# DLRM tower on one core: the last picked embedding table serves tiles 1 to 3 only, and its matmuls move behind the first tile's products

## Chip, cores and metric

One of the eight cores of a Trainium2 chip runs the program. The metric is the device time of one execution in microseconds (us), lower is better; the median of several runs counts.

## What is computed

For each of 512 samples: 26 embedding rows of 128 values are looked up, all inner products among them and with the sample's dense row are formed, and a three-layer perceptron is applied.

```python
e = stack([tbl_f[ids[:, f]] for f in range(26)], axis=1)      # 512 x 26 x 128, float32
sd = einsum('bfd,bd->bf', e, dense)                           # dense with each row
ss = einsum('bfd,bgd->bfg', e, e)                             # row with row
pairs = ss[:, iu, ju]                                         # upper triangle, 325 values
h = concatenate([dense, sd, pairs, dense], axis=1)            # 607 columns
h = maximum(h @ W_top1 + b_top1, 0)                           # 607 x 512
h = maximum(h @ W_top2 + b_top2, 0)                           # 512 x 256
y = h @ W_top3                                                # 256 x 1
```

The tables have 1000, 1250, 12500 or 125000 rows.

## The kernel before

**Tiles.** The 512 samples are four tiles t = 0 to 3 of 128 samples. "Vector v" is the dense row for v = 0 and the row of table v - 1 for v = 1 to 26. All vectors of all tiles are to end in `vecsT`, transposed (the 128 values of a row down the partitions, then tile, sample, vector).

**Two ways to a row.** 18 of the 26 tables are gathered: GpSimd (POOL, lines 299 to 308) issues one indirect DMA for each table and tile, 72 in all, tile after tile, into three slots of `vecs`; each tile's 19 vectors (the dense one and 18 gathered) form six groups g of 4, 4, 4, 4, 2 and 1, of which group 0 holds the dense vector and so only 3 gathers, and each group has a semaphore of its own. TensorE transposes a group (L512) into one of the two banks of `tp` (even groups bank 0, emptied by VectorE; odd groups bank 1, emptied by ScalarE; L320 to L327), and waits ahead of each group for its gathers to land and for the bank to be empty (lines 506 to 509). The other 8 tables, `picks` (seven of 1000 rows, one of 1250), are picked by matmul: SyncE loads the whole table, and a one-hot matrix of the wanted rows (125 partitions x 8 or 10 columns r x 512 samples) is multiplied with it, for all four tiles at once. float32 is kept by splitting the table into a high part `tab_hi` and a rest `tab_lo`.

**A picked table u, engine by engine.** TensorE spreads the ids over the partitions twice, into two banks of `gram` (`wanted_dve` L584, `wanted_act` L587), passes the high part through PSUM for the subtraction (`passed`, the other two banks of `gram`, L595), multiplies the high part (L611) and the low part (L620) into bank u % 2 of `mlp`. VectorE makes 6 or 7 of the one-hot columns (L389) and the low part (L393); ScalarE makes 2 or 3 columns (L458 Abs, L462 Relu), the high part (L450), and copies the result to its place in `vecsT` (`place`, L468). The eight tables follow each other from the start to about 56 us; TensorE does tile 0's transposes between them (`SETUP_GROUPS`, line 199, says after which table).

**Then the tiles.** `products(t)` on TensorE (L524) multiplies each sample's vectors with each other into the four banks of `gram`, in three parts (matmuls 0 to 12, 12 to 24 and 24 to 32, bounds `M1`, `M2`), with transposes of the next tile between the parts. `products(t)` on VectorE and ScalarE (L339, one half each, 16 copies + 16 copies) then copies `gram` into `Z`; the next tile's products wait for both halves. Layer 1 is `layer1_dense` (L537, dense rows by `Wda`, the sum of the two weight blocks of the dense rows, L401) and `layer1_pairs` (L545, from `Z`), then layer2 (L555) and layer3 (L562). `idle` (L569) issues matmuls whose result nobody uses. The order of every engine's work is written out by hand: VectorE lines 371 to 429, ScalarE 438 to 498, TensorE 572 to 673. `Z[1]` lies in `Wdb`, so L401 must come before the second tile's copies. `h1` and `h2` are not used before layer 1 and 2 of the first tile.

Of the kernel before, what the change touches and what calls it, by code (L numbers as in the profile page):

```python
# [11 lines left out]
P = 128  # L12
# [3 lines left out]
def dlrm_tower_kernel(nc, dense, ids, tables, W1, b1, W2, b2, W3, out):  # L16
# [69 lines left out]
    with ExitStack() as ctx:  # L86
# [68 lines left out]
        ids_spread_dve = sem("ids_spread_dve")  # L155
        ids_spread_act = sem("ids_spread_act")
        hi_passed = sem("hi_passed")
        apart_ready = sem("apart_ready")
# [39 lines left out]

        SETUP_GROUPS = [[], [], [0, 1], [2], [3], [4], [5]] + [[]] * (NPK - 7)

# [86 lines left out]
        @block.gpsimd  # L287
        def _(pool):
            nc.gpsimd.memset(ident[:], 0.0).then_inc(ident_zero, 1)
            for n in row_no:  # L290
                nc.gpsimd.iota(row_no[n][:], [[1, n]], base=0, channel_multiplier=n,
                               allow_small_or_imprecise_dtypes=True).then_inc(row_no_ready, 1)
                nc.gpsimd.iota(row_neg[n][:], [[-1, n]], base=0, channel_multiplier=-n,
                               allow_small_or_imprecise_dtypes=True).then_inc(row_no_ready, 1)
            pool.wait_ge(ident_zero, 1)
            nc.gpsimd.affine_select(out=ident[:], in_=ident[:], compare_op=ALU.not_equal, fill=1.0, base=0,
                                    pattern=[[-1, P]], channel_multiplier=1).then_inc(ident_ready, 1)
            pool.wait_ge(ids_all_loaded, 16)
            for t in range(NT):
                for g, vs in enumerate(GROUPS):  # L300
                    if t >= SLOTS:

                        pool.wait_ge(tp_full[g % 2], GPE * (t - SLOTS) + g // 2 + 1)
                    for v in vs:
                        if v:
                            nc.gpsimd.indirect_dma_start(  # L306
                                vecs[:, t % SLOTS, AT[v], :], None, tables[v - 1],
                                bass.IndirectOffsetOnAxis(ids_all[:, t, v - 1:v], 0)).then_inc(gathered[t][g], 16)

        def copy_out(e, eng, copy, relu):  # L310


            def transposes(t, groups):
                for g in groups:
# [7 lines left out]
                    for n, v0, nv in runs(GROUPS[g]):  # L322
                        last = copy(vecsT[:, t, :, v0:v0 + nv],  # L323
# [8 lines left out]
            def products(t):  # L332
                eng.wait_ge(gram_full, t + 1)

                def fill(j, k, n_rows, c0):
# [29 lines left out]
        def _(dve):  # L365
# [17 lines left out]
            dve.wait_ge(row_no_ready, 2 * len(row_no))  # L383
            for u in range(NPK):
                dve.wait_ge(ids_spread_dve, u + 1)
                if u >= 2:
                    dve.wait_ge(selected, u - 1)
                for r in range(RS[u] - ON_ACT[u]):
                    nc.vector.tensor_scalar(onehot[:, u % 2, r, :], wanted_dve, row_no[RS[u]][0:KP, r:r + 1],  # L389
                                            None, ALU.is_equal).then_inc(onehot_dve, 1)  # L390
                for n, (r, r1) in enumerate(CHUNKS[u]):
                    dve.wait_ge(hi_passed, chunks(u) + n + 1)
                    nc.vector.tensor_tensor(tab_lo[:, u % 2, r:r1], table[:, u % TB, r:r1],  # L393
                                            passed[(chunks(u) + n) % 2][:, 0:r1 - r], ALU.subtract).then_inc(lo_ready, 1)
# [37 lines left out]
        def _(act):  # L432
# [19 lines left out]
            def one_hot(u):  # L452
                if u >= 2:
                    act.wait_ge(selected, u - 1)
                act.wait_ge(ids_spread_act, u + 1)
                rs = range(RS[u] - ON_ACT[u], RS[u])
                for r in rs:
                    nc.scalar.activation(onehot[:, u % 2, r, :], wanted_act, ACT.Abs,  # L458
                                         bias=row_neg[RS[u]][0:KP, r:r + 1]).then_inc(apart_ready, 1)
                for n, r in enumerate(rs):  # L460
                    act.wait_ge(apart_ready, made(u, True) + n + 1)
                    nc.scalar.activation(onehot[:, u % 2, r, :], onehot[:, u % 2, r, :].bitcast(F32), ACT.Relu,  # L462
                                         bias=1.0, scale=-1.0).then_inc(onehot_act, 1)

            def place(u):

                act.wait_ge(selected, u + 1)
                nc.scalar.copy(vecsT[:, :, :, picks[u]],  # L468
                               mlp[:, u % 2, :].rearrange("d (t b) -> d t b", b=P)).then_inc(placed, 1)

            high_part(0)
            for u in range(NPK):
                one_hot(u)
                if u + 1 < NPK:
                    high_part(u + 1)
# [25 lines left out]
        def _(pe):  # L501
            def transposes(t, groups):
                for g in groups:
# [3 lines left out]
                    if g == 0:  # L507
                        pe.wait_ge(dense_loaded, 16)
                    pe.wait_ge(gathered[t][g], 16 * (len(GROUPS[g]) - (g == 0)))
                    for n, v in enumerate(GROUPS[g]):  # L510
                        src = vecs[:, t % SLOTS, AT[v], :] if v else dense_sb[:, t, :]
                        last = nc.tensor.transpose(tp[:, e, n * P:(n + 1) * P], src, ident[:])  # L512
# [66 lines left out]
            def spread(u):  # L579

                one = ident_r[0:F, picks[u] - 1:picks[u]].to_broadcast([F, KP])
                if u:
                    pe.wait_ge(onehot_dve, made(u, False))
                nc.tensor.matmul(wanted_dve, one, idsT[:], start=True, stop=True).then_inc(ids_spread_dve, 1)  # L584
                if u:
# [11 lines left out]

            spread(0)
            for u in range(NPK):
                if u >= 2:  # L600
                    pe.wait_ge(placed, u - 1)
                pe.wait_ge(hi_ready, u + 1)
                for n in range(2):
                    pass_high(u, n)
                for r in range(RS[u]):
# [3 lines left out]
                    else:  # L609
                        pe.wait_ge(onehot_act, made(u, True) + n + 1)  # L610
                    nc.tensor.matmul(mlp[:, u % 2, :], tab_hi[:, u % 2, r, :], onehot[:, u % 2, r, :],  # L611
                                     start=(r == 0), stop=False)
                if u + 1 < NPK:
                    spread(u + 1)
                for n in range(2, len(CHUNKS[u])):
                    pass_high(u, n)
                for r in range(RS[u]):
                    if r % CH == 0:
                        pe.wait_ge(lo_ready, chunks(u) + r // CH + 1)
                    last = nc.tensor.matmul(mlp[:, u % 2, :], tab_lo[:, u % 2, r, :], onehot[:, u % 2, r, :],  # L620
                                            start=False, stop=(r == RS[u] - 1))
                last.then_inc(selected, 1)
                if u == 0:
                    pe.wait_ge(rows_loaded, 48)
# [72 lines left out]
```

## Time and profile before

| what | us |
|---|---|
| runs | 118.8, 118.86, 120.92 |
| median | 118.86 |
| profiled execution, its own time | 119.15 |
| its span, first to last instruction | 117.3 |
| outside the span | 1.85 |
| PE / DVE / ACT / POOL busy, share of the span | 91% / 68% / 57% / 59% |

PE is TensorE (PEld its weight loads), DVE VectorE, ACT ScalarE, POOL GpSimd, SP SyncE. "L524" is line 524 of the kernel. "Idle before" is the time in which an engine stood still ahead of an instruction, with what ended it; "issue" means that it waited for nothing that the profile shows.

### The profile page before, as it was taken

The page shows a single profiled execution, that of the slowest core. Times are in us where ns is not written, and L with a number is a line of the kernel's source. Part 1 is how long each engine was busy: PE and PEld are TensorE (multiplying, and loading weights), DVE is VectorE, ACT ScalarE, POOL GpSimd, SP SyncE. Part 2 cuts the span into 40 slices and gives each one's busy share as a digit, 9 for nine tenths or more (in the row PEclk, how much of TensorE's full clock was granted, in tenths as well). Part 3 has the DMA queues.
Part 4 walks back from the last instruction along what each step waited for, and adds up shares of the span by engine and source line. Part 5 has one row for each costly group of instructions (what it writes and reads, how often), then busy time and mean ns, then how long its engine had stood idle before and what let it go on. Part 6 is the DMA issues. An engine that isn't in the chain of part 4 may idle for free.

```text
span 117.3 us, 2678 instructions
## 1 busy us (share of the span) xinstructions
PE 107.1 (91%) x1038; PEld 85.6 (73%) x1038; DVE 80.1 (68%) x188; ACT 66.3 (57%) x151; POOL 69.2 (59%) x82
## 2 busy tenths in 40 slices
PE   0779999999989999998799999979999989999992
PEld 0265658486745756665799988969899889998980
DVE  5596999998799999994435964795189413079221
ACT  7293859699863969571525933780188402178021
POOL 4776776776777777777777767767767400000000
PEclk9999999999999999999999999999999999999999
DMA  3999999998536522211211212212212100000000
GB/s 77 259 247 249 241 232 233 249 208 199 143 112 191 150 78 60 64 48 45 71 46 50 67 45 57 60 45 60 57 50 59 53 0 3 6 6 0 0 0 1
DMA packets 5079, 11.21 MB, mean 96 GB/s; under 512 B 1805, under 2 KB 2325, under 8 KB 5018
## 3 DMA queue, kind: packets, MB, share of 16 engines
q1 hardware_dynamic: 2762, 6.32, 21.7%
q0 software_dynamic: 2304, 4.72, 15.6%
q8 instruction: 8, 0.13, 0.5%
q14 instruction: 5, 0.04, 0.1%
HBM read 11.03 MB, written 0.00 MB: 94 GB/s over the span
## 4 chain that ended last, share of the span: by engine, by line
PE 57%; DVE 32%; issue 4%; DMA 3%; ACT 1%; SPq 1%; ACTq 0%
DVE onehot L389 16%; PE gram L524 14%; PE mlp L611 9%; DVE Wdb L339 8%; PE mlp L545 6%; PE tp L512 6%; PE mlp L555 5%; PE mlp L620 5%; DVE Z L339 4%; PE tp L545 3%; DMA table<-in_tbl_dram 3%; PE gram L595 2%; DVE tab_lo L393 2%; PE mlp L537 2%; PE gram L584 2%
## 5 line engine op out<-in xcount | busy, mean ns | idle before, releaser
L306 POOL DMA_INDIRECT vecs<-in_tbl_dram,ids_all x72 | 68.1, 946 | 22.8 <-issue 21.3
L389 DVE TENSOR_SCALAR onehot<-gram,row_no 125x512 fp32r<-125x512 f32 x49 | 32.9, 739 | 2.8 <-PE gram L584 2.8
L611 PE MATMUL mlp<-onehot,tab_hi 125*128 125x512 f32 x66 | 20.8, 440 | 1.0 <-DVE onehot L389 1.0
L611 PEld LDWEIGHTS mlp<-onehot,tab_hi 125*128 125x128 f32 x66 | 12.8, 203 | 7.7 <-DVE onehot L389 5.4
L524 PE MATMUL gram<-vecsT 128*64 128x54 f32 x512 | 17.0, 223 | 1.0 <-DVE Wdb L339 0.7
L524 PEld LDWEIGHTS gram<-vecsT 128*64 128x64 f32 x512 | 15.8, 138 | 2.7 <-issue 2.4
L620 PE MATMUL mlp<-onehot,tab_lo 125*128 125x512 f32 x66 | 17.2, 403 | 0.0
L458 ACT ACTIVATE onehot<-gram,row_neg 125x512 fp32r<-125x512 f32 x17 | 10.7, 685 | 9.4 <-PE gram L587 9.4
L620 PEld LDWEIGHTS mlp<-onehot,tab_lo 125*128 125x128 f32 x66 | 11.9, 188 | 4.4 <-DVE tab_lo L393 1.8
L323 DVE COPY vecsT<-tp 128x256 f32<-128x256 f32 (+1 forms) x24 | 9.2, 436 | 8.3 <-PE tp L512 8.2
L323 ACT COPY vecsT<-tp 128x128 f32<-128x128 f32 (+2 forms) x16 | 7.5, 523 | 11.3 <-PE tp L512 11.2
L339 DVE COPY Wdb<-gram 32x128 f32<-32x128 f32 (+3 forms) x32 | 9.0, 283 | 6.1 <-PE gram L524 5.6
L393 DVE TENSOR_TENSOR tab_lo<-table,gram 125x512 fp32r<-125x512 f32 (+1 forms) x17 | 10.6, 661 | 1.1 <-PE gram L595 1.1
L339 ACT COPY Wdb<-gram 32x128 f32<-32x128 f32 (+3 forms) x32 | 8.3, 258 | 4.3 <-PE gram L524 3.9
L512 PE MATMUL tp<-ident,vecs 128*128 128x128 f32 x72 | 10.5, 276 | 0.0
L450 ACT CAST tab_hi<-table 125x1024 fp32r<-125x1024 f32 (+1 forms) x8 | 8.6, 1073 | 3.4 <-DMA table<-in_tbl_dram 3.1
L339 ACT COPY Z<-gram 32x128 f32<-32x128 f32 (+3 forms) x32 | 8.3, 259 | 3.9 <-issue 2.8
L468 ACT COPY vecsT<-mlp 128x512 f32<-128x512 f32 x8 | 8.7, 1086 | 3.1 <-PE mlp L620 3.1
L339 DVE COPY Z<-gram 32x128 f32<-32x128 f32 (+3 forms) x32 | 9.0, 283 | 2.0 <-PE gram L524 0.8
L462 ACT ACTIVATE onehot<-onehot 125x512 fp32r<-125x512 f32 x17 | 9.7, 630 | 0.0
L512 PEld LDWEIGHTS tp<-ident,vecs 128*128 128x128 f32 x72 | 8.2, 141 | 0.8
L434 ACT ACTIVATE h<-mlp,cols 128x128 f32<-128x128 f32 x10 | 3.4, 366 | 8.6 <-PE mlp L555 6.8
(57 smaller groups left out, 109.0 us busy)
## 6 DMA issues: line engine op xcount, KB each, us to landing
table<-in_tbl_dram SPq DMA_DIRECT2D x7, 448.0 KB
vecs<-in_tbl_dram,ids_all POOLq DMA_INDIRECT x72, 3.5
table<-in_tbl_dram SPq DMA_DIRECT2D x1, 560.0 KB
W2s<-in_W_top_dram SPq DMA_DIRECT2D x1, 512.0 KB
Wz<-in_W_top_dram SPq DMA_DIRECT2D x25, 16.0 KB
table<-in_tbl_dram SPq DMA_DIRECT2D x7, 52.0 KB
dense_sb<-in_r_dense_features_dram SPq DMA_DIRECT2D x1, 256.0 KB, 5.6
Wda<-in_W_top_dram SPq DMA_DIRECT2D x1, 256.0 KB, 11.7
```

Of the source, the lines that this page charges most:

```text
L306: nc.gpsimd.indirect_dma_start(vecs[:, t % SLOTS, AT[v], :], None, tables[v - 1], bass.IndirectOffsetOnAxis(ids_all[:, t, v - 1:v], 0)).th ...
L323: last = copy(vecsT[:, t, :, v0:v0 + nv], bank[:, n * P:(n + nv) * P].rearrange("d (v b) -> d b v", v=nv))
L339: return copy(Z[t % 2][QUAD * k:QUAD * k + n_rows, :, NM * j:NM * (j + 1)], src[:, c:c + ZC, :])
L389: nc.vector.tensor_scalar(onehot[:, u % 2, r, :], wanted_dve, row_no[RS[u]][0:KP, r:r + 1], None, ALU.is_equal).then_inc(onehot_dve, 1)
L393: nc.vector.tensor_tensor(tab_lo[:, u % 2, r:r1], table[:, u % TB, r:r1], passed[(chunks(u) + n) % 2][:, 0:r1 - r], ALU.subtract).then_inc ...
L458: nc.scalar.activation(onehot[:, u % 2, r, :], wanted_act, ACT.Abs, bias=row_neg[RS[u]][0:KP, r:r + 1]).then_inc(apart_ready, 1)
L462: nc.scalar.activation(onehot[:, u % 2, r, :], onehot[:, u % 2, r, :].bitcast(F32), ACT.Relu, bias=1.0, scale=-1.0).then_inc(onehot_act, 1)
L512: last = nc.tensor.transpose(tp[:, e, n * P:(n + 1) * P], src, ident[:])
L524: last = nc.tensor.matmul(gram[CT * i:CT * (i + 1), m // MB, o:o + GC], vecsT[:, t, b:b + SM, :].rearrange("d b v -> d (b v)"), vecsT[:, t ...
L545: last = nc.tensor.matmul(l1_acc[t][n], Wz[:, g, n * P:(n + 1) * P], Z[t % 2][:, g, :], start=False, stop=(g == ZC - 1), skip_group_check= ...
L611: nc.tensor.matmul(mlp[:, u % 2, :], tab_hi[:, u % 2, r, :], onehot[:, u % 2, r, :], start=(r == 0), stop=False)
L620: last = nc.tensor.matmul(mlp[:, u % 2, :], tab_lo[:, u % 2, r, :], onehot[:, u % 2, r, :], start=False, stop=(r == RS[u] - 1))
```

## The change

The last picked table (index `LATE` = 7, vector 23) is picked for tiles 1 to 3 alone, 384 columns in place of 512. Tile 0 gathers its 128 rows: GpSimd issues one gather more, as the last of tile 0 (group 5, now two vectors), into `vecs_late`, which is `h2[:, 0, :]`. The table's ids come through one bank (`wanted_act`) and ScalarE copies them to SBUF (`wanted_late`, in `h1`), from where both engines make the one-hot columns. Its low part is made right behind the seventh table; its one-hot columns are made among tile 1's transposes; its 16 matmuls stand behind `products(0)` on TensorE, where `layer1_dense(0)` and the 12 rounds of `idle` stood, and `place(7)` stands behind `products(0)` on ScalarE. `layer1_dense(0)` moves behind `products(1)`, L401 behind tile 2's transposes on VectorE. Tile 0's groups 3, 4 and 5 are transposed a table or two earlier.

```diff
+    LATE = NPK - 1
+    def group(t, g):
+        return GROUPS[g] + picks[LATE:] if t == 0 and g == NG - 1 else GROUPS[g]
+        wanted_late = zeros[0:KP, P:B]
+        vecs_late = h2[:, 0, :]
-        SETUP_GROUPS = [[], [], [0, 1], [2], [3], [4], [5]] + [[]] * (NPK - 7)
+        SETUP_GROUPS = [[], [], [0, 1], [2, 3], [4, 5]] + [[]] * (LATE - 5)
 # GpSimd
-                    for v in vs:
+                    for v in group(t, g):
                         if v:
                             nc.gpsimd.indirect_dma_start(
-                                vecs[:, t % SLOTS, AT[v], :], None, tables[v - 1],
+                                vecs[:, t % SLOTS, AT[v], :] if v in AT else vecs_late, None, tables[v - 1],
 # VectorE
-            for u in range(NPK):
+            for u in range(LATE):
...
-            dve.wait_ge(wd_loaded, 32)
-            nc.vector.tensor_tensor(Wda[:], Wda[:], Wdb[:], ALU.add).then_inc(wd_ready, 1)
-            transposes(0, SETUP_GROUPS[NPK - 1])
+            transposes(0, SETUP_GROUPS[LATE - 1])
+            dve.wait_ge(selected, LATE - 1)
+            low_part(LATE)
+            def one_hot_late(first, last):
+                for r in range(first, last):
+                    nc.vector.tensor_scalar(onehot[:, LATE % 2, r, P:B], wanted_late, row_no[RS[LATE]][0:KP, r:r + 1],
+                                            None, ALU.is_equal).then_inc(onehot_dve, 1)
-            transposes(1, range(NG))
+            transposes(1, [0])
+            dve.wait_ge(wanted_late_ready, 1)
+            one_hot_late(0, 3)
+            transposes(1, [2])
+            one_hot_late(3, RS[LATE] - ON_ACT[LATE])
+            transposes(1, [4])
             products(0)
             transposes(2, range(NG))
+            dve.wait_ge(wd_loaded, 32)
+            nc.vector.tensor_tensor(Wda[:], Wda[:], Wdb[:], ALU.add).then_inc(wd_ready, 1)
             products(1)
 # ScalarE
-            place(NPK - 1)
-            transposes(0, SETUP_GROUPS[NPK - 1])
+            act.wait_ge(ids_spread_act, LATE + 1)
+            nc.scalar.copy(wanted_late, wanted_act[:, P:B]).then_inc(wanted_late_ready, 1)
+            place(LATE - 1)
+            transposes(0, SETUP_GROUPS[LATE - 1])
             act.wait_ge(cols_ready, 1)
-            transposes(1, range(NG))
+            transposes(1, [1])
+            act.wait_ge(wanted_late_ready, 1)
+            columns(LATE, wanted_late, P)
+            transposes(1, [3, 5])
             products(0)
+            place(LATE)
             transposes(2, range(NG))
 # TensorE
-            pe.wait_ge(wd_ready, 1)
-            pe.wait_ge(placed, NPK)
+            pe.wait_ge(hi_ready, LATE + 1)
+            for n in range(len(CHUNKS[LATE])):
+                pass_high(LATE, n)
             pe.wait_ge(pad_zeroed, 1)
             transposes(1, [0, 1])
+            pe.wait_ge(placed, LATE)
+            pe.wait_ge(wanted_late_ready, 1)
+            pe.wait_ge(lo_ready, chunks(NPK))
             products(0, 0, M1)
             transposes(1, [2, 3])
             products(0, M1, M2)
             transposes(1, [4, 5])
             products(0, M2, NM)
-            layer1_dense(0)
+            pick_high(LATE, P)
+            pick_low(LATE, P)
             transposes(2, [0, 1])
-            idle(mlp[:, 1, :], 12)
+            pe.wait_ge(placed, NPK)
             products(1, 0, M1)
             transposes(2, [2, 3])
             products(1, M1, M2)
             transposes(2, [4, 5])
             products(1, M2, NM)
+            pe.wait_ge(wd_ready, 1)
+            layer1_dense(0)
             pe.wait_ge(wz_loaded, 16 * len(wz_parts()))
             pe.wait_ge(w2_loaded, 16)
             layer1_pairs(0, range(N1T))
```

`pick_high` and `pick_low` are the loops of L611 and L620 as functions with a first column; the loop over the tables runs to `LATE` in place of `NPK`.

## Rows read from the trace of the kernel before

**Rows 1.** The page: groups of instructions on POOL and VectorE, busy and mean, idle before.
```profile
L306 POOL DMA_INDIRECT vecs<-in_tbl_dram,ids_all x72 | 68.1, 946 | 22.8 <-issue 21.3
L389 DVE TENSOR_SCALAR onehot<-gram,row_no 125x512 fp32r<-125x512 f32 x49 | 32.9, 739 | 2.8 <-PE gram L584 2.8
```
**Rows 2.** The chain that ended last, 48 to 79 us: start, length, what.
```profile
48.41 4.01 DVE onehot L389 x6
...
52.46 0.96 PE mlp L611 x3
53.42 1.84 PE mlp L620 x8
55.26 1.15 issue
56.41 1.06 PE tp L512 x8
...
63.18 0.28 DVE Z L339
...
68.05 1.61 PE gram L524 x48
...
78.69 1.61 PE gram L524 x48
```
**Rows 3.** The timeline, 50 to 68 us: start, length, instructions, idle before.
```profile
50.48 0.70 PE L595 MATMUL gram<-tab_hi,ident_r 125*125 125x512 f32 x2
52.33 1.27 DVE L393 TENSOR_TENSOR tab_lo<-table,gram 125x512 fp32r<-125x512 f32 x2
55.30 1.01 ACT L468 COPY vecsT<-mlp 128x512 f32<-128x512 f32 x1 [3.09 <-PE mlp L620]
63.18 4.34 ACT L339 COPY Z<-gram 32x128 f32<-32x128 f32 x16 [0.67 <-PE gram L524]
64.93 2.84 PE L569 MATMUL mlp<-ident 128*128 128x128 f32 x24
```
**Rows 4.** The timeline of POOL, first gathers and the last of tile 2.
```profile
2.83 1.10 POOL L306 DMA_INDIRECT vecs<-in_tbl_dram,ids_all  x1 [1.17 <-DMA ids_all<-in_ids_dram]
4.23 0.95 POOL L306 DMA_INDIRECT vecs<-in_tbl_dram,ids_all  x1 [0.30 <-issue]
5.48 0.94 POOL L306 DMA_INDIRECT vecs<-in_tbl_dram,ids_all  x1 [0.30 <-issue]
...
69.17 0.95 POOL L306 DMA_INDIRECT vecs<-in_tbl_dram,ids_all  x1 [0.30 <-issue]
```
**Rows 5.** The gathers issued between 65 and 70 us: time to landing.
```profile
DMA to landing us min/median/max: 2.4/2.5/2.5
```
**Rows 6.** The timeline of weight loads, 71.5 to 80 us.
```profile
72.15 0.31 PEld L512 LDWEIGHTS tp<-ident,vecs 128*128 128x128 f32 x3
72.63 1.01 PEld L524 LDWEIGHTS gram<-vecsT 128*64 128x64 f32 x32 [0.17 <-issue]
73.70 3.65 PEld L545 LDWEIGHTS mlp<-Z,Wz 128*128 128x128 f32 x32
77.38 0.36 PEld L512 LDWEIGHTS tp<-ident,vecs 128*128 128x128 f32 x3
78.66 1.51 PEld L524 LDWEIGHTS gram<-vecsT 128*64 128x64 f32 x48 [0.92 <-issue]
```
**Rows 7.** The timeline: the moved part of layer 1, tile 3's last gather and transposes.
```profile
63.06 0.97 PEld L537 LDWEIGHTS mlp<-denseT,Wda 128*128 128x128 f32 x8
91.64 0.94 POOL L306 DMA_INDIRECT vecs<-in_tbl_dram,ids_all  x1 [0.30 <-issue]
97.07 0.36 PEld L512 LDWEIGHTS tp<-ident,vecs 128*128 128x128 f32 x3
```
**Rows 8.** The timeline of TensorE at the start: the same two passes, early and later.
```profile
6.52 1.21 PE L595 MATMUL gram<-tab_hi,ident_r 125*125 125x512 f32 x2 [0.59 <-ACT tab_hi L450]
14.24 0.72 PE L595 MATMUL gram<-tab_hi,ident_r 125*125 125x512 f32 x2
```
**Rows 9.** Busy time by stretch: PE, PEld, DVE, ACT, POOL, granted clock, DMA share, GB/s.
```profile
0.00:12.00 12.00, 7.70 (x18) 4.22 (x18) 8.34 (x17) 6.91 (x11) 8.12 (x18) 1.00 0.84 210
```
**Rows 10.** The timeline of VectorE at the start.
```profile
2.84 0.78 DVE L379 COPY Wz<-h 128x512 f32<-128x512 f32 x2
```

More of the change, by code:

```diff
@@ L321, in transposes @@
                              bank[:, 0:P].rearrange("d (m j) -> d j m", j=GS))
-                    for n, v0, nv in runs(GROUPS[g]):
+                    for n, v0, nv in runs(group(t, g)):
                         last = copy(vecsT[:, t, :, v0:v0 + nv],
@@ L333, in products @@
                 eng.wait_ge(gram_full, t + 1)
+                if t == 1:
+                    eng.wait_ge(wd_ready, 1)
                 def fill(j, k, n_rows, c0):
@@ L383, in _, with low_part @@
             dve.wait_ge(row_no_ready, 2 * len(row_no))
-            for u in range(NPK):
+            def low_part(u):
+                for n, (r, r1) in enumerate(CHUNKS[u]):
+                    dve.wait_ge(hi_passed, chunks(u) + n + 1)
+                    nc.vector.tensor_tensor(tab_lo[:, u % 2, r:r1], table[:, u % TB, r:r1],
+                                            passed[(chunks(u) + n) % 2][:, 0:r1 - r], ALU.subtract).then_inc(lo_ready, 1)
+            for u in range(LATE):
                 dve.wait_ge(ids_spread_dve, u + 1)
@@ L390, in _ @@
                                             None, ALU.is_equal).then_inc(onehot_dve, 1)
[L391 to L394, printed above, removed]
+                low_part(u)
                 if u == 1:
@@ L455, in one_hot, with columns @@
                 act.wait_ge(ids_spread_act, u + 1)
+                columns(u, wanted_act, 0)
+            def columns(u, wanted, b0):
                 rs = range(RS[u] - ON_ACT[u], RS[u])
                 for r in rs:
-                    nc.scalar.activation(onehot[:, u % 2, r, :], wanted_act, ACT.Abs,
+                    nc.scalar.activation(onehot[:, u % 2, r, b0:B], wanted, ACT.Abs,
                                          bias=row_neg[RS[u]][0:KP, r:r + 1]).then_inc(apart_ready, 1)
@@ L467, in place @@
                 act.wait_ge(selected, u + 1)
-                nc.scalar.copy(vecsT[:, :, :, picks[u]],
-                               mlp[:, u % 2, :].rearrange("d (t b) -> d t b", b=P)).then_inc(placed, 1)
+                t0 = 1 if u == LATE else 0
+                nc.scalar.copy(vecsT[:, t0:NT, :, picks[u]],
+                               mlp[:, u % 2, t0 * P:B].rearrange("d (t b) -> d t b", b=P)).then_inc(placed, 1)
             high_part(0)
-            for u in range(NPK):
+            for u in range(LATE):
                 one_hot(u)
-                if u + 1 < NPK:
-                    high_part(u + 1)
+                high_part(u + 1)
                 if u >= 1:
@@ L508, in transposes @@
                         pe.wait_ge(dense_loaded, 16)
-                    pe.wait_ge(gathered[t][g], 16 * (len(GROUPS[g]) - (g == 0)))
-                    for n, v in enumerate(GROUPS[g]):
-                        src = vecs[:, t % SLOTS, AT[v], :] if v else dense_sb[:, t, :]
+                    pe.wait_ge(gathered[t][g], 16 * (len(group(t, g)) - (g == 0)))
+                    for n, v in enumerate(group(t, g)):
+                        src = vecs[:, t % SLOTS, AT[v], :] if v in AT else vecs_late if v else dense_sb[:, t, :]
                         last = nc.tensor.transpose(tp[:, e, n * P:(n + 1) * P], src, ident[:])
@@ L583, in spread @@
                     pe.wait_ge(onehot_dve, made(u, False))
-                nc.tensor.matmul(wanted_dve, one, idsT[:], start=True, stop=True).then_inc(ids_spread_dve, 1)
+                if u != LATE:
+                    nc.tensor.matmul(wanted_dve, one, idsT[:], start=True, stop=True).then_inc(ids_spread_dve, 1)
                 if u:
@@ L596, in pass_high, with pick_high @@
                                  start=True, stop=True).then_inc(hi_passed, 1)
[L598 to L604, printed above, removed]
+            def pick_high(u, b0):
                 for r in range(RS[u]):
@@ L610, in _, with pick_low @@
                         pe.wait_ge(onehot_act, made(u, True) + n + 1)
-                    nc.tensor.matmul(mlp[:, u % 2, :], tab_hi[:, u % 2, r, :], onehot[:, u % 2, r, :],
+                    nc.tensor.matmul(mlp[:, u % 2, b0:B], tab_hi[:, u % 2, r, :], onehot[:, u % 2, r, b0:B],
                                      start=(r == 0), stop=False)
[L613 to L616, printed above, removed]
+            def pick_low(u, b0):
                 for r in range(RS[u]):
@@ L619, in _ @@
                         pe.wait_ge(lo_ready, chunks(u) + r // CH + 1)
-                    last = nc.tensor.matmul(mlp[:, u % 2, :], tab_lo[:, u % 2, r, :], onehot[:, u % 2, r, :],
+                    last = nc.tensor.matmul(mlp[:, u % 2, b0:B], tab_lo[:, u % 2, r, :], onehot[:, u % 2, r, b0:B],
                                             start=False, stop=(r == RS[u] - 1))
                 last.then_inc(selected, 1)
+            spread(0)
+            for u in range(LATE):
+                if u >= 2:
+                    pe.wait_ge(placed, u - 1)
+                pe.wait_ge(hi_ready, u + 1)
+                for n in range(2):
+                    pass_high(u, n)
+                pick_high(u, 0)
+                spread(u + 1)
+                for n in range(2, len(CHUNKS[u])):
+                    pass_high(u, n)
+                pick_low(u, 0)
                 if u == 0:
```

5 lines of the change are left out of this document (3 added, 2 removed).

## The prediction, written before the changed kernel ran

> **What bounds the kernel now.** I read the page first, then the chain that ended last, then the timeline of each stretch that the change touches. The page shows TensorE busy for 91% of the span, and GpSimd with one gather after another, 0.946 us each [rows 1]. The chain [rows 2] says what the end hangs on. Up to 52.4 us it is mostly VectorE's one-hot columns, six of about 0.67 us for each picked table; then the eighth table's matmuls, 0.96 + 1.84 us; then 1.15 us named "issue". That one is a wait: ScalarE's copy of the result, 1.01 us from 55.30 [rows 3], and TensorE starts at 56.41. Tile 1's transposes and the products of tile 0 follow to 63.16, the copies into Z from 63.18 to 67.96 (16 of about 0.29 us), tile 1's products from 68.05, and tile 2's products from 78.69.
>
> The number that decides is on no chain. GpSimd's gathers are a clock of their own. The first three start at 2.83, 4.23 and 5.48, the last of tile 2 at 69.17 [rows 4] and the last of tile 3 at 91.64 [rows 7]. Counting from zero, gather n starts at 4.23 + 1.2486 (n - 1): 0.945 us for itself and 0.30 us between two, whatever the other engines do. Tile 2's gathers are n = 36 to 53. A gather lands 2.5 us after its start [rows 5], so the last one of tile 2 lands at 71.65. TensorE loads that vector for its transpose as the third of the three from 72.15, at about 72.3 [rows 6]. So before the change there are only some 0.7 us between the landing and the use.
>
> **The change part by part.**
>
> The eighth table leaves the path. Tables 0 to 6 cost what they cost. Tile 0's groups 3 to 5 are transposed earlier (7 transposes and one more for vector 23, 0.12 us each): beside VectorE's one-hot columns, for which TensorE waits there anyway, so nothing; if that cover were gone, 0.5 us in one place. The first spread of ids (L584) for the eighth table goes too. The two passes for table 7 end, as now, at about 51.1 (0.70 us from 50.48 [rows 3]), and its low part (1.27 us for two pieces) ends at about 52.0 in place of 53.6, because no six one-hot columns stand ahead of it. Tile 1's first transposes start at about 51.1 in place of 56.41, end at 52.1, and `products(0)` starts there: `place(6)`, 1.0 to 1.1 us from 50.4, is done at 51.5, and the ScalarE copy of the ids, bounded by its 0.7 us for 512 columns, is behind it. From there VectorE has three copies of group 0 (1.45 us), six one-hot columns of 384 (1.9 us if they run at the pace of the SBUF-to-SBUF copies, 0.39 us for 512 columns [rows 10]; 3.2 us if they run as from PSUM) and two more sets of copies (0.92 and 0.42). It is ready between 56.8 and 58.0; ScalarE with four operations of some 0.47 us and its copies at 57.1. `products(0)` on TensorE takes 6.7 us as now and ends at 57.8. So the copies into Z start at 57.8, not 63.18: 5.4 us gained.
>
> Behind `products(0)` TensorE has 16 matmuls of 384 columns, bounded by 0.21 us of weight load each, 3.4 us to 61.2, and tile 2's first transposes to 62.3 (gathered, see below, by 59.1). VectorE's copies end at 62.6, ScalarE's (4.34 [rows 3]) at 62.2, but the new `place(7)` of 0.8 us, scaled from 1.01 for 512, stands behind them: 63.0. `products(1)` starts at 63.05 in place of 68.05. Up to here the change has gained 5.0 us.
>
> Then the gathers take it back. Tile 0 has one gather more, so every later gather is 1.25 us later. Tile 2's are now n = 37 to 54. Its groups have landed at 54.1, 59.1, 64.1, 69.1, 71.6 and 72.9 (last starts 51.7, 56.7, 61.7, 66.7, 69.2 and 70.4, plus 2.5). TensorE comes to group 3 at about 65.2 and waits, in order, until 69.1: 3.9 us. Nothing can pass it, as its queue holds `products(1)`, layer 1 and all later tiles. It does group 3 and the second part of the products by 71.2, waits for group 4 to 71.6 and for group 5 to 72.95 with 0.05 us to wake. Its last transpose loads at 72.95 in place of 72.35: **+0.6 us** against before. The 5 us are all gone in two waits for gathers.
>
> Behind `products(1)` stands `layer1_dense(0)`, 0.97 us [rows 7]. Before, TensorE ran weight loads from 73.70 to 77.74 and then stood still for 0.92 us, until the second copies were done [rows 6]. Now it has 4.04 + 0.97 + 0.17 us of switching = 5.2 us, against 4.96 from 73.70 to 78.66: **+0.2 us**. L401 (0.68 us) lies in VectorE's wait for the late gather: nothing; with that cover gone it would stand right ahead of the copies and cost up to 0.7 us. From `products(2)` on, everything is as before, 0.8 us later. Tile 3's groups have room: its last gather now starts at 92.9 and lands at 95.3, its transposes stand at 97.07 [rows 7] + 0.8.
>
> The sum: 0.6 + 0.2 = 0.8 us on a profiled execution of 119.15 us, so 119.95. That execution lies 0.29 us above the median of 118.86, so on the median's scale I forecast **119.65 us**. About 2% is what a measurement of this kernel can tell from no change.
>
> Two costs have no row of their own. The first is the gathers' pace while VectorE makes its six columns from SBUF. The row nearest to it: the first gather ran while VectorE copied SBUF to SBUF (two in 0.78 us [rows 10]), took 1.10 us in place of 0.945, and the next came 1.40 us later and not 1.25 [rows 4]. That is 0.15 us for two such instructions, or only what a first gather costs. Bounds: 0 and, if each of the six held GpSimd for its full length of 0.3 us, 1.9 us. I take 0, because the row is the very first gather and cannot tell the two causes apart; at its rate six would cost 0.45. The Trainium skill ("SBUF — State Buffer", section "Who interferes with whom") says that a VectorE `tensor_scalar` in a two-port mode and GpSimd lock each other out for the whole instruction. By that rule the delay goes onto the now deciding gathers, and it is a rival below.
>
> The second is TensorE's pace behind a long wait. No row of before has one of 3.9 us; the longest is the 1.15 us above, and the 3.1 us between the first transposes of tile 2 and `products(1)` are filled by 2.84 us of unused matmuls [rows 3], which this change removes. At the start, after a standstill, two passes took 1.21 us that later take 0.72 [rows 8], though the granted clock reads 1.00, its 2.4 GHz level, in the stretch [rows 9]; so the row of the clock does not show this state and the durations do. The Trainium skill ("TensorE: Matmul & The Clock Gate", section "Loop structure matters more than you think") says that a TensorE which waits for a DMA between matmuls runs its next ones at the low clock. Bounds: 0, and for the worst case all TensorE work from 72.95 up to `products(2)` at half pace: 1.1 + 5.0 us more. I take 0 for the forecast.
>
> **The rivals.**
>
> A. *Slow matmuls behind the wait for group 3.* For it: 3.9 us without a matmul at 65.2 and 1.8 more by 72.9, and the early rows [rows 8]. Against it: TensorE is full until 65.2, and between 69.1 and 71.6 there are 0.4 us to spare plus 1.3 us to 72.95, in which it may recover unseen. It decides if the slow state lasts beyond 72.95. Each microsecond of work in it there costs up to a microsecond, as TensorE and VectorE are level up to `products(2)`. With two such microseconds: 119.65 + 2.0 = 121.65, slower by over 2%; if it is gone by about 74 us, 120.3.
>
> B. *The late one-hot columns hold up the gathers.* At the row's rate 0.45 us: 120.1; at the bound 1.9 us: 121.5. The starts of GpSimd between 52 and 58 us would be more than 1.25 us apart.
>
> C. *The gathers don't bind.* If the gather added to tile 0 were free, tile 2's last would land at 71.65 and be used 0.6 us earlier than before: 118.4 us. If tile 2's gathers did not matter at all, TensorE would reach tile 3's last transpose early and wait there until 95.35 in place of 97.3: 2 us gained, 116.9. Even that is within 2%. Nothing speaks for it: 71 steps of GpSimd have one length.
>
> D. *The full 5 us stay*, 113.9. That needs gathers that come at the time of use; the steps of 1.2486 us exclude it.
>
> **How the numbers follow.** Forecast 0.60 (own range 119.0 to 120.2). A 0.24, about half of it above 121.2. B alone 0.08. C 0.07. D 0.01. The range reaches from 118.5 (the free gather of C, or scatter of the runs) to 121.7 (A with 2 us). Faster by over 2% (below 116.5): 0.02. Slower by over 2% (above 121.2): 0.13, from A and the end of B. Within 2%: 0.85.
>
> **What would show it.** Right: Z copies of tile 0 start near 57.8 and `products(1)` near 63.05; 73 gathers, starts 1.25 us apart; TensorE idle for 3.5 to 4 us near 65 us, released by a gather, and again until about 72.9; tile 2's products near 79.5; layer 1's dense part behind `products(1)`. Wrong: matmuls or weight loads of tile 1's products at twice 0.03 us a piece (A); gaps over 0.30 us between gathers at 52 to 58 us (B); a landing other than 2.5 us after the start; tile 0's products later than 52.5 us, which would only shorten the wait; any wait at tile 3's gathers.

## The result, and the profile after

The changed kernel took 120.69 us (median of four runs: 121.21, 120.17, 121.48, 120.15), the kernel before 119.03 in the same comparison. The ratio is 1.0133, 95% interval 1.0074 to 1.0192: slower by 1.3%, where 119.65 was forecast in a range of 118.5 to 121.7. Later comparisons ran on other chips, where the median of the kernel before was up to 120.95 with disturbed runs in it; ratios leave those out, so ratios are what is compared below. The profiled execution took 121.21 us, span 119.4.

The first stage went as worked out. The timeline after, TensorE and the engines it waits for (compare [rows 2] and [rows 3]):

```profile
57.37 4.76 DVE L354 COPY Z<-gram 32x128 f32<-32x128 f32 x16 [0.77 <-PE gram L564]
...
62.59 1.61 PE L564 MATMUL gram<-vecsT 128*64 128x54 f32 x48 [1.41 <-ACT vecsT L503]
...
69.60 1.09 PE L552 MATMUL tp<-ident,vecs 128*128 128x128 f32 x4 [4.41 <-DMA vecs<-in_tbl_dram,ids_all]
...
70.61 2.81 PE L564 MATMUL gram<-vecsT 128*64 128x54 f32 x48
...
73.36 0.90 PE L552 MATMUL tp<-ident,vecs 128*128 128x128 f32 x3
...
74.19 1.52 PE L564 MATMUL gram<-vecsT 128*64 128x54 f32 x32
```

The copies into Z start at 57.37 and not 63.18, tile 1's products at 62.59 and not 68.05: 5.8 and 5.5 us ahead. Then TensorE stands for 4.41 us with a DMA as the releaser. The 48 matmuls and weight loads behind it take 2.81 us where the same 48 took 1.61. The chain after says the rest:

```profile
66.91 2.55 DMA vecs<-in_tbl_dram,ids_all
69.46 0.14 issue
69.60 1.09 PE tp L552 x4
70.68 2.75 PE gram L564 x48
73.43 0.83 PE tp L552 x3
74.26 1.45 PE gram L564 x32
75.71 1.09 PE mlp L577 x8
76.80 3.57 PE mlp L585 x32
80.37 0.44 PE tp L552 x4
80.81 1.54 PE gram L564 x48
```

Everything ahead of 66.91 on this chain is GpSimd, gather after gather back to the ids at the start; of VectorE's one-hot columns, 15.5% of the chain before, nothing is left. Tile 2's products start at 80.81, not 78.69 [rows 2]: 2.1 us late, and the end is as late (119.4 to 117.3). Busy times and granted clock by stretch (columns as in [rows 9]):

```profile
62.00:66.00 4.00, 2.24 (x52) 1.90 (x52) 2.29 (x8) 1.34 (x3) 3.08 (x4) 1.00 0.19 49
66.00:69.00 3.00, 0.00 (x0) 0.00 (x0) 0.13 (x1) 0.00 (x0) 2.39 (x3) 0.87 0.25 66
69.00:72.00 3.00, 2.40 (x30) 2.10 (x32) 0.00 (x0) 0.69 (x2) 2.09 (x4) 0.50 0.17 44
72.00:76.00 4.00, 4.00 (x66) 3.51 (x63) 1.28 (x3) 0.63 (x2) 3.08 (x4) 0.62 0.20 53
```

The clock falls while TensorE stands and is at 0.50, its 1.2 GHz level, when the gathers have landed. And GpSimd in the stretch where VectorE makes the six late columns:

```profile
52.52 1.05 DVE L425 TENSOR_SCALAR onehot<-h,row_no 125x384 fp32r<-125x384 f32 x3
52.91 1.14 POOL L318 DMA_INDIRECT vecs<-in_tbl_dram,ids_all  x1 [0.30 <-issue]
...
54.36 0.95 POOL L318 DMA_INDIRECT vecs<-in_tbl_dram,ids_all  x1 [0.30 <-issue]
54.59 1.22 DVE L425 TENSOR_SCALAR onehot<-h,row_no 125x384 fp32r<-125x384 f32 x3
55.61 1.01 POOL L318 DMA_INDIRECT vecs<-in_tbl_dram,ids_all  x1 [0.30 <-issue]
```

Two gathers take 1.14 and 1.01 us in place of 0.945, and the last of tile 2 starts at 70.66 where 70.4 was forecast.

### The profile page after: what moved, and what is told of

It is laid out like the page before. It is cut to its first block, busy times and chain, and to the rows that moved or that the text cites. A ratio compares the mean times of both kernels' runs of the same rounds, so it can differ in the third digit from the quotient of the medians.

```text
span 119.4 us, 2635 instructions
## 1 busy us (share of the span) xinstructions
PE 105.1 (88%) x1014; PEld 84.6 (71%) x1014; DVE 77.9 (65%) x188; ACT 66.2 (55%) x153; POOL 70.4 (59%) x83
## 3 DMA queue, kind: packets, MB, share of 16 engines
q0 software_dynamic: 2336, 4.79, 15.5%
## 4 chain that ended last, share of the span: by engine, by line
POOL 41%; PE 35%; issue 14%; DVE 4%; DMA 4%; ACT 0%
POOL vecs L318 40%; PE gram L564 10%; PE mlp L585 9%; PE mlp L595 5%; DVE Wdb L354 4%; PE tp L552 3%; PE tp L585 3%; PE mlp L577 3%; DMA vecs<-in_tbl_dram,ids_all 2%; DMA ids_all<-in_ids_dram 1%; PE mlp L602 1%; POOL h L318 1%; DVE y L430 1%; PE gram L602 0%; ACT h L465 0%
## 5 line engine op out<-in xcount | busy, mean ns | idle before, releaser
L411 DVE TENSOR_SCALAR onehot<-gram,row_no 125x512 fp32r<-125x512 f32 x43 | 28.9, 741 | 2.0 <-PE gram L625 2.0
L646 PE MATMUL mlp<-onehot,tab_hi 125*128 125x512 f32 (+1 forms) x66 | 19.8, 428 | 0.8 <-DVE onehot L411 0.8
L564 PE MATMUL gram<-vecsT 128*64 128x54 f32 x512 | 18.6, 235 | 1.9 <-ACT vecsT L503 1.4
L564 PEld LDWEIGHTS gram<-vecsT 128*64 128x64 f32 x512 | 17.3, 149 | 4.0 <-ACT vecsT L503 2.3
L653 PE MATMUL mlp<-onehot,tab_lo 125*128 125x512 f32 (+1 forms) x66 | 16.7, 395 | 0.0
L552 PE MATMUL tp<-ident,vecs 128*128 128x128 f32 x72 | 11.2, 290 | 4.8 <-DMA vecs<-in_tbl_dram,ids_all 4.8
L492 ACT ACTIVATE onehot<-gram,row_neg 125x512 fp32r<-125x512 f32 x15 | 9.5, 685 | 7.8 <-PE gram L628 7.8
L496 ACT ACTIVATE onehot<-onehot 125x512 fp32r<-125x512 f32 (+1 forms) x17 | 9.5, 617 | 0.0
L503 ACT COPY vecsT<-mlp 128x512 f32<-128x512 f32 (+1 forms) x8 | 8.5, 1062 | 1.6 <-PE mlp L653 1.6
```

Source lines behind the costliest of these rows:

```text
L492: nc.scalar.activation(onehot[:, u % 2, r, b0:B], wanted, ACT.Abs, bias=row_neg[RS[u]][0:KP, r:r + 1]).then_inc(apart_ready, 1)
L496: nc.scalar.activation(onehot[:, u % 2, r, b0:B], onehot[:, u % 2, r, b0:B].bitcast(F32), ACT.Relu, bias=1.0, scale=-1.0).then_inc(onehot_ ...
L564: last = nc.tensor.matmul(gram[CT * i:CT * (i + 1), m // MB, o:o + GC], vecsT[:, t, b:b + SM, :].rearrange("d b v -> d (b v)"), vecsT[:, t ...
L646: nc.tensor.matmul(mlp[:, u % 2, b0:B], tab_hi[:, u % 2, r, :], onehot[:, u % 2, r, b0:B], start=(r == 0), stop=False)
L653: last = nc.tensor.matmul(mlp[:, u % 2, b0:B], tab_lo[:, u % 2, r, :], onehot[:, u % 2, r, b0:B], start=False, stop=(r == RS[u] - 1))
```

## The experiments

Theory G: the gathers set the time (one more in tile 0 makes tile 2's last one late), and the half clock behind the wait adds to it. Rival M: the late pick, its copy and the moved dense part cost the time. All times are against the kernel before on the same chip.

**Fewer gathers.** `one_gather_less` leaves out the added gather (tile 0's vector 23 takes vector 26's rows, so its output is another one):

```diff
-                    for v in group(t, g):
+                    for v in GROUPS[g]:
-  ... if v in AT else vecs_late if v else dense_sb[:, t, :]
+  ... if v in AT else vecs[:, 0, AT[26], :] if v else dense_sb[:, t, :]
```

> The changed kernel without the gather added to tile 0; tile 0's vector 23 takes the rows of vector 26, so the output of tile 0 is another one. Theory G: every later gather 1.25 us earlier, so the wait ahead of group 3 is 3.2 us in place of 4.4, and the time falls by 1.0 to 1.3 us to about 119.5 if the clock still dips, by up to 2 us to 118.7 if it doesn't. Rival M: no change, 120.7.

Measured: 118.97 us, ratio 0.9991 (0.9949 to 1.0032), so 1.4% of the time is back with one of 73 gathers gone; that is 1.7 us, more than the 1.25 us between two gathers. Its runs with a mean clock of 1.00 or 0.985 lie between 118.67 and 119.1, two with 0.971 at 120.15 and 120.81: part of the loss is the clock. M predicted no change.

`four_less` and `before_four_less` leave out tile 1's group 1 (its transposes read the dense rows), in the changed kernel and in the one before, so tile 1's output is another one:

```diff
-                        if v:
+                        if v and (t, g) != (1, 1):
```

> The changed kernel without the four gathers of tile 1's group 1; their transposes read the dense rows, so tile 1's output is another one. All later gathers come 5.0 us earlier and tile 2's lie before their use. Theory G: no wait over 0.5 us near 65 us, clock 1.00, and the 5 us that the first stage gained stay: products of tile 2 at about 74 us, time 114.0 to 114.8. Rival M: 119.5 to 120.7.

> The kernel before with the same four gathers left out (the control for the run above). Theory G: before the change the gathers bind nothing, so 118.8 to 119.2, no change. If the gathers had already bound the kernel before, it would be faster by 0.5 us or more.

Measured: 115.14 us, ratio 0.9673 (0.9639 to 0.9708), and for the control 118.95, ratio 1.0017 (0.9985 to 1.0048). The median lies 0.3 us above the expected 114.0 to 114.8: 3.9 us are gained at the end, not all of the 5 us of the first stage, and what took the rest is open. The granted clock is 1.00 and TensorE has no wait for a gather. In the profiled execution the tables came late and the copies into Z start at 59.72, 2.4 us later than in the changed kernel's trace; still tile 2's products start 3.0 us ahead of the kernel before. From the chain of four_less:

```profile
75.31 0.44 PE tp L555 x4
75.75 1.54 PE gram L567 x48
```

With room for the gathers the change is worth 3.3%; before it, gathers bind nothing. Rival M is out as the cause of the loss: all its parts are in this kernel.

**The added gather alone.** `before_extra` adds it to the kernel before, into `h2`, read by nobody:

```diff
+                    if t == 0 and g == NG - 1:
+                        nc.gpsimd.indirect_dma_start(h2[:, 0, :], None, tables[22],
+                            bass.IndirectOffsetOnAxis(ids_all[:, 0, 22:23], 0)).then_inc(gathered[t][g], 16)
```

> The kernel before with the added gather alone (table 22's rows of tile 0 into h2, read by nobody). Theory G: all later gathers 1.25 us later, the last of tile 2 lands at about 72.95 in place of 71.65, and its transpose waits 0.6 us: 119.6 to 119.9. If a gather's landing had more room than I read, no change.

Measured: ratio 1.0207 (1.018 to 1.0235), 121.2 to 121.9 us. More than expected, and at least as much as the whole change. The mean clock was 1.00 in the profiled execution and 0.985 or 0.986 in the three others, which took 0.3 to 0.6 us more. The chain shows why the added gather costs so much:

```profile
70.46 3.88 DMA vecs<-in_tbl_dram,ids_all
74.34 0.14 issue
74.47 0.30 PE tp L516
```

The last gather of tile 2 starts at 70.46 as worked out, but lands after 3.88 us and not 2.5 [rows 5]. While it is under way a block of instructions (q8, 0.02 MB) is loaded; the queues between 71 and 72 us of this run, packets, MB and share:

```profile
q0 software_dynamic: 22, 0.02, 8.4%
q8 instruction: 1, 0.02, 8.0%
```

Over the fourteen traces of this case, fifteen of the 245 gathers behind 44 us whose landing is known took 3.4 us or more (2.5 is usual). Behind every one of the fifteen a block load (q8, once q14) began 1.0 to 1.7 us after the gather's start, and no q8 load at that distance left the gather under 3.29 us. Loads at other distances mostly did less: in extra_shifted, below, the one at 86 us began 0.4 us after a gather, which took 2.7, and four of five q14 loads at the same distance left 2.5 to 2.7 us.

The trace of the kernel before had such a landing at this very place. Its gather at 70.42 us, the first of tile 3, which nobody waits for yet, met a q8 load that began at 71.8:

```profile
L306 POOL DMA_INDIRECT vecs<-in_tbl_dram,ids_all x1: 941/941/941, 70.4 to 70.4; - x1
DMA to landing us min/median/max: 3.4/3.4/3.4
```

The added gather puts the last gather of tile 2 there, and [rows 5] stops just ahead of it, at 70 us. `extra_shifted` moves the loads:

```diff
+            tiny(10)      # before idsf_ready; tiny: matmuls of 8 columns into tp, read by nobody
+            tiny(6)       # before idsT_ready
+            tiny(10)      # behind spread(0)
```

> The kernel before with the added gather, as in before_extra, and 26 tiny matmuls (8 columns, 104 instructions, read by nobody) in TensorE's waits of the first 7 us, so that every later block of its instructions is loaded about 104 instructions earlier. In before_extra the block loaded at 71 to 72 us fell on the last gather of tile 2 (landed 3.9 us after its start). Theory L (the load of an instruction block makes the gather under way land late): the block comes at 68 to 70 us, the last gather of tile 2 lands 2.5 us after its start, and the time is 119.6 to 120.6, 1 us or more under before_extra. Rival (a late landing is chance, or hangs on the gather's number): 121.2 to 121.8 as in before_extra.

Measured: ratio 1.0065 (1.0024 to 1.0107), 119.75 to 120.96 us: 1.4% under before_extra, and 0.8 us over the kernel before, where the late use of the gather was forecast at 0.6. The profiled execution had its tables 1.7 us later than the kernel before, which hides the gather, and its block came at 71 us again, now 1.3 to 2.3 us after the start of tile 1's products and not 2.8 to 3.8, and 0.6 us after the start of the last gather and not 1.5; the tile's last transposes have no wait. So the time changes when instructions are added far ahead of the load, as Theory L says; that the load missed the last gather in the faster executions isn't in a trace.

**The clock.** `fill` puts unused matmuls into both waits (16 and 4 rounds of `idle`), `fill_wide` does it with four and one of 512 columns, `fill_once` with four in the first wait alone:

```diff
-            transposes(2, [2, 3])
+            transposes(2, [2])
+            pe.wait_ge(tp_copied[1], 7)
+            idle_wide(4)
+            transposes(2, [3])
```

> The changed kernel with matmuls that nobody uses in TensorE's two waits for tile 2's gathers: 16 rounds ahead of group 3, 4 rounds ahead of group 5. Theory G (the gathers set the time, and the half clock behind the wait adds to it): the granted clock stays at 1.00 between 66 and 76 us, tile 1's products keep about 0.032 us a matmul, tile 2's products start 1.0 to 1.3 us earlier than in the changed kernel, time 119.5 to 119.9. Rival M (the matmuls of the late pick, the late copy to its place and the moved dense part cost the time, the clock's dip lies in slack): no change, 120.5 to 120.9.

Measured: clock 1.00, but 120.66 to 121.22, ratio 1.0152 (1.0094 to 1.021). No gain, where 119.5 to 119.9 was expected and M's number was 120.5 to 120.9; what speaks against M are the runs above. The trace says what took the gain: the last gather of tile 2 lands 3.5 us after its start, with a block load that began at 71.7 us.

> The changed kernel with the same filling of the two waits as in the run fill, but with matmuls of 512 columns, four and one of them, so that hardly any instructions are added. In fill the gather of tile 2's last group landed 3.5 us after its issue and not 2.5, when a block of TensorE's instructions (q8) was loaded at 70 to 72 us. If that load is what made it late, it now falls elsewhere, near 74 us, and the time is 119.6 to 120.2 with a clock of 1.00. If matmuls in the wait make gathers late, 120.6 to 121.2 as in fill.

Inconclusive: 120.54 to 123.01, no comparison; in the profiled execution the tables ended 3.7 us late and hid the gathers.

> The changed kernel with the first wait alone filled, by four matmuls of 512 columns. Theory G with the half clock as the second term: granted clock 1.00, tile 1's products at 0.032 us a matmul, tile 2's products 1.0 to 1.3 us earlier than in the changed kernel (at 79.5 to 79.8), fastest runs 119.6 to 120.1. If the half clock cost nothing: 120.2 and above, as the changed kernel's fastest.

Measured: 120.27, ratio 1.0074 (1.0043 to 1.0105), fastest 119.94. Eight of twelve runs had a clock of 1.00; the four others had 0.972 and took 121.8 to 122.3, so the filling did not hold the clock up every time, and why is open. Its timeline, where the changed kernel has 70.61, 74.19 and 80.74:

```profile
71.11 1.61 PE L564 MATMUL gram<-vecsT 128*64 128x54 f32 x48
...
73.38 0.30 PE L552 MATMUL tp<-ident,vecs 128*128 128x128 f32 x1 [0.28 <-DMA vecs<-in_tbl_dram,ids_all]
73.61 1.14 PE L564 MATMUL gram<-vecsT 128*64 128x54 f32 x32
...
79.78 1.61 PE L564 MATMUL gram<-vecsT 128*64 128x54 f32 x48
```

At full clock tile 2's products start at 79.78, 1.0 us before the changed kernel's, though the last gather of tile 2 starts no earlier (70.71, 70.66 there): that is the half clock's share of the changed kernel's profiled execution. The tables came 2.5 us later in this one (copies into Z from 59.89), and the time hides it: what the gathers decide does not move with the tables. In the times alone the clock's share is not clear of noise, as the interval of fill_once overlaps the changed kernel's 1.0074 to 1.0192.

The changed kernel's runs fall in two pairs, 120.15 and 120.17 at a mean clock of 0.986, 121.21 and 121.48 at 0.971. The first pair is as fast as fill_once. No trace of it exists; in the trace of one_hots_twice, below, whose mean clock is 0.986 too, the full clock is back ahead of the last 32 matmuls:

```profile
70.39 2.81 PE L567 MATMUL gram<-vecsT 128*64 128x54 f32 x48
73.13 0.86 PE L555 MATMUL tp<-ident,vecs 128*128 128x128 f32 x3
73.92 1.14 PE L567 MATMUL gram<-vecsT 128*64 128x54 f32 x32
```

So in the first pair the slow stretch probably lay in the wait for the last gather.

`before_no_idle` is the kernel before without the filling it had:

```diff
-            idle(mlp[:, 1, :], 12)
```

> The kernel before without its 12 rounds of unused matmuls: TensorE stands still for about 3.1 us ahead of tile 1's products, shorter than the 4.4 us behind which the changed kernel ran at half clock. If a wait of this length is enough: a granted clock under 1.00 behind it, tile 1's products at twice 0.032 us a matmul, time 120 to 122. If not: clock 1.00 and 118.8 to 119.2.

Measured: ratio 1.0079 (1.004 to 1.0118), clock 0.986 in all eleven runs. Its timeline of TensorE:

```profile
70.56 1.99 PE L524 MATMUL gram<-vecsT 128*64 128x54 f32 x48 [2.95 <-DVE Z L339]
72.48 1.97 PE L512 MATMUL tp<-ident,vecs 128*128 128x128 f32 x8
```

and its busy times and granted clock (columns as in [rows 9]):

```profile
73.00:76.00 3.00, 3.00 (x53) 2.67 (x53) 0.91 (x3) 0.70 (x2) 2.39 (x3) 0.67 0.22 59
```

TensorE stood still for 2.95 us behind a full stretch, and its granted clock was at the 1.2 GHz level for a part of what followed (0.67 is a mean of both levels). From tile 1's products to tile 2's it took 1.5 us more than in the kernel before; the ratio says 0.9 us.

**The late columns.** `one_hots_twice` makes each of VectorE's six twice:

```diff
+                    nc.vector.tensor_scalar(onehot[:, 1 - LATE % 2, r, P:B], wanted_late,
+                                            row_no[RS[LATE]][0:KP, r:r + 1], None, ALU.is_equal)
```

> The changed kernel with each of VectorE's six late one-hot columns made twice (the second into columns that are free). In the changed kernel two gathers took 1.14 and 1.01 us, not 0.945, while these ran. Theory P (VectorE instructions from SBUF to SBUF hold the gathers up): twelve of them hold up more gathers, the step from the gather at about 52 us to the one at 59 us grows by 0.3 to 0.9 us more. Rival: these two lengths were chance, at most 0.3 us over the pace in all.

Measured once: the gathers from 51.78 to 59.55 start 0.28 us over their pace, as much as in the changed kernel, 120.56 us. My expectation missed: four gathers are drawn out a little (0.97 to 1.04 us) where two were, and the sum is the same.

The traces say why. In the fourteen of them 24 gathers start while VectorE is in an instruction with SBUF on both sides (a late column, or the sum into Wda). 21 are drawn out, each by what was left of that instruction at the gather's start less 0.12 to 0.14 us: in the changed kernel 0.33 us were left and the gather took 0.20 us more, then 0.20 left and 0.07 more. The three others had 0.12 us or less left and took 0.945. The longest, from before_four_less (0.53 us left, 0.40 more):

```profile
53.00 0.69 DVE L401 TENSOR_TENSOR Wda<-Wda,Wdb 128x512 f32<-128x512 f32 x1
53.16 1.35 POOL L306 DMA_INDIRECT vecs<-in_tbl_dram,ids_all  x1 [0.30 <-issue]
```

Of some 840 gathers that start in a VectorE instruction that reads PSUM, one took 0.03 us more and the others nothing. And an instruction that starts with the gather under way is no hindrance: in the changed kernel the sum into Wda began 0.02 us behind a gather, and they took 0.70 us (0.68 elsewhere) and 0.945 us. So VectorE is the cause, but it can take no more from a gather than the rest of one instruction; making every column twice gives it more instructions, not more gathers.

**A version that beats both.** `reorder` takes the changed kernel and lets TensorE work in the waits: tile 1's products and 4.6 us of layer 1 come ahead of tile 2's late groups, and tile 3's groups stand later too.

```diff
-            transposes(2, [2, 3])
-            products(1, M1, M2)
-            transposes(2, [4, 5])
-            products(1, M2, NM)
+            transposes(2, [2])
+            products(1, M1, NM)
             pe.wait_ge(wd_ready, 1)
             layer1_dense(0)
-            layer1_pairs(0, range(N1T))
-            transposes(3, [0])
+            layer1_pairs(0, [0, 1])
+            transposes(2, [3])
+            layer1_pairs(0, [2, 3])
+            transposes(2, [4, 5])
             products(2, 0, M1)
             layer2(0)
+            transposes(3, [0])
...
-            transposes(3, [1, 2])
+            transposes(3, [1])
             layer2(1)
-            transposes(3, [3])
+            transposes(3, [2])
             layer3(1)
             layer1_dense(2)
             layer1_pairs(2, [0, 1])
-            transposes(3, [4, 5])
+            transposes(3, [3])
             layer1_pairs(2, [2, 3])
+            transposes(3, [4, 5])
```

> The changed kernel, but TensorE does not wait in tile 2's transposes with ready work behind them: tile 1's products run on behind group 2, then layer 1 of tile 0, with group 3 in the middle of it and groups 4 and 5 behind it, so 4.6 us of layer 1 lie in the wait; tile 3's groups stand later too. The copies on VectorE and ScalarE follow the new order. Theory G: no wait over 1 us for a gather until tile 3's last, tile 2's products at 74 to 75 us, tile 3's products right behind its last gather (issued at about 93, landed at about 95.6), end 17.9 us later plus 0.7 for transpose and copy: 115.8 to 116.6 us, faster than before by 2 to 2.7%. Rival M (the late matmuls and moved parts cost the time): 119.5 or more.

> The kernel before with the same new order of transposes and layer 1, as the control: its tile 1 products start at 68 us, when most gathers have landed. Theory G: tile 2's products wait for the second copies as before, 118.5 to 119.5. If the order alone were the gain, it would come to 117 or less here too.

Measured: 117.35 us, ratio 0.9859 (0.9789 to 0.9928), its fastest 117.17; the control 121.35, ratio 1.0149 (1.0071 to 1.0227). The control missed its expected 118.5 to 119.5: the order by itself costs the old kernel 1.5%. In its trace TensorE waits at 80.35, 81.37 and 104.07 us, 0.7 to 0.85 us each, for ScalarE's copies of late groups, for which the kernel before does not wait there. With the change the order gains. Its chain at the end:

```profile
93.38 3.41 DMA vecs<-in_tbl_dram,ids_all
96.79 0.14 issue
96.93 0.32 PE tp L557
```

It now hangs on the very last gather, as expected, but the median is 0.75 us over the expected band: the gather starts at 93.38, not 93, and lands after 3.41 us with an instruction load (q14) between 94 and 96 us.

## Why the prediction was right or wrong

- **The eighth table leaves the path, 5.0 us gained by `products(1)`**: right. 5.4 and 5.0 were forecast for Z and `products(1)`; 5.8 and 5.5 were measured. four_less shows 3.9 us of this gain reaching the end when the gathers allow.
- **The gathers take it back**: right, and the point on which the result turns. A wait of 3.9 us for group 3 was forecast at 65.2, 4.4 us came at 65.2; the added gather shifts all others by 1.25 us.
- **The late use of the last gather, +0.6, and the dense part, +0.2**: right in sum. In fill_once the last 32 matmuls of `products(1)` start at 73.61, not 72.63 [rows 6]: 0.7 us for the late use and 0.3 for the gather's start at 70.7 and not 70.4. From there to `products(2)` it is 6.17 us, not 6.06: 0.1 for the dense part. That the late use cost so little was in part luck: it rests on a landing 2.5 us after the start, while the kernel before had 3.4 us for the gather at 70.42. In the changed kernel no block load began between 62 and 74 us; in before_extra and fill one did, and the last gather landed 1.4 and 1.0 us later.
- **The late columns, taken as 0**: 0.28 us in the trace, inside the bounds, and VectorE is the cause; so the gathers' pace is not 1.2486 us whatever the other engines do. The first gather, the row that was used, could not give the price: it takes 1.10 us in all fourteen traces. What was left out is that only the instruction under way at a gather's start counts, so the six columns reached two gathers and stayed far from the bound of 1.9 us.
- **TensorE's pace behind a long wait, taken as 0**: this is the step that failed. It measured 1.0 us in the profiled execution, and the two pairs of runs, 120.2 and 121.3, differ in their clock. Rival A, given 0.24, is what happened: the clock fell in all four runs, and the two in which it fell further took about 1 us longer. Its own estimate of up to 2 us was too large: 2.4 us of slowness came in the profiled execution (1.09, 2.75, 0.83 and 1.45 us for work that takes 0.60, 1.54, 0.48 and 1.10 at full clock), and most of it lay in the wait for the last group, as argued. The note that the clock's row does not show the state was too wide as well: the row reads 1.00 at the start [rows 9], but 0.50 here. The rows agree with the Trainium skill ("TensorE: Matmul & The Clock Gate", section "Loop structure matters more than you think"), by which a long wait for a DMA between matmuls leaves TensorE at the low clock. The hint that A deserved more than 0.24 was, in the kernel before, the 2.84 us of unused matmuls ahead of `products(1)` [rows 3]: without them, before_no_idle shows, it would have fallen there too.
- **The terms together**: 0.8 us from the forecast, 0.3 from the gathers' pace, 1.0 from the clock make 2.1, the 2.1 us by which the spans differ. In the median of four runs it is 1.66 us, as the clock differs from run to run. The forecast of +0.8 us was half of this; the time stayed inside the stated range because the range had been drawn wide enough for A.
- **Rivals B, C, D**: no case for C or D. B's price was 0.45 by its row, 0.28 came.

## What to carry to other kernels

A stream that never waits, here gathers at one per 1.25 us, is a deadline for each tile: write down when each group lands and when it is used before shortening anything ahead of it; 0.7 us of room was all there was against 5 us to be gained. A change that speeds up the stage ahead and adds one item to the stream lost here, until the consumer is reordered so that ready work stands ahead of the late item (1.4% faster than before in place of 1.3% slower). A new wait on TensorE (2.95 and 4.41 us here) is priced with the half clock behind it, not at its length alone. And when an item moves to another place in time, the row for its landing is read at the new place: the row of 2.5 us came from 65 to 70 us, and 3.4 us stood at 70.4.

## What the hardware showed unexpectedly

- A gather landed 3.3 to 3.9 us after its start, not 2.5, when a q8 block load began 1.0 to 1.7 us after that start. Where the gather decides, this costs 1 us or more, and 104 added instructions elsewhere took 1.4% off (before_extra against extra_shifted).
- A gather that starts while VectorE is in an instruction with SBUF on both sides is drawn out by the rest of that instruction less 0.13 us, in 21 of 21 cases with 0.19 us or more left. Seven of these are the sum into Wda, with two inputs in SBUF (in reorder 0.47 us left, 1.28 us in place of 0.945). The Trainium skill ("SBUF — State Buffer", section "Who interferes with whom") says that a VectorE instruction with two SBUF inputs contends with a GpSimd instruction that reads SBUF; the rows agree, where VectorE's came first.
